# The reciprocal root of a LayerNorm's variance with tokens on partitions, four columns wide

### What is the reference?

```python
h = tok(x)                                   # patch embedding and two window-attention blocks
h = concatenate([h, txt], axis=1)            # (16, 3168, 64)
h = h + attn(_layernorm(h))                  # LayerNorm, GRU in both directions, gate, out projection
h = h + ffn(_layernorm(h))                   # 8 experts, top 2, GELU

def _layernorm(x, axis=-1, eps=1e-05):
    m = mean(x); v = var(x)                  # over the 64 channels of a token
    return (x - m) / sqrt(v + eps)
```

### What was edited?

The variance product takes the squares as weights and two columns of `mean` as moving data, twice: the result has the 128 tokens of a column half on partitions, and four columns (two column halves, two batch halves). Copies, guess and both Newton rounds work on 128x4; both rounds now stand in step 19 % 16. ScalarE then spreads the four columns to 4 x 64, TensorE turns them back in two 128x128 transposes in the second half of bank `B`, and ScalarE copies them to `rs`. The normalizing product is one step later, the copy of the routing weights (`AT_CT`) too, and the guess is one step earlier. The order of GpSimd's stages is otherwise kept.

```diff
-AT_DIFFER, AT_VAR, AT_GUESS, AT_NEWTON, AT_RESCALE, AT_NEWTON_2, AT_NORM = 5, 18, 19, 19, 23, 24, 26
+AT_DIFFER, AT_VAR, AT_GUESS, AT_NEWTON, AT_WIDEN, AT_RSTD, AT_KEEP_RSTD, AT_NORM = 5, 18, 18, 19, 23, 24, 26, 27
-AT_TURN, AT_CT, AT_SPLIT, AT_B2 = 40, 42, 43, 48
+AT_TURN, AT_CT, AT_SPLIT, AT_B2 = 40, 43, 43, 48
...
-        vs = [mb(f"vs{k}", [128, 2 * IT * HB]) for k in (0, 1)]
+        var, nw, guess, *vs = (mb(k, [128, 4]) for k in ("var", "nw", "guess", "vs0", "vs1"))
+        wide_rs = mb("wide_rs", [128, 4, C])
...
-                    mm(A_[:, 0:TW], mean[:], sq[:]).then_inc(on["var_ready"], 1)
+                    for c in (0, 1):
+                        last = mm(A_[:, 2 * c:2 * c + 2], sq[:, 128 * c:128 * c + 128], mean[:, 0:128:C])
+                    last.then_inc(on["var_ready"], 1)
+                n = due(i, AT_RSTD, j)
+                if n is not None:
+                    pe.wait_ge(on["widened"], n + 1)
+                    pe.wait_ge(on["cen_kept"], n + 1)
+                    for c in (0, 1):
+                        last = nc.tensor.transpose(B_[:, TW + 128 * c:TW + 128 * c + 128],
+                                                   wide_rs[:, 2 * c:2 * c + 2].rearrange("p a c -> p (a c)"), ident[:])
+                    last.then_inc(on["rstd_ready"], 1)
...
-                    A(var[:], A_[:, 0:TW], ACT.Identity, bias=eps[:]).then_inc(on["var_kept"], 1)
+                    A(var[:], A_[:, 0:4], ACT.Identity, bias=eps[:]).then_inc(on["var_kept"], 1)
...
-                    A(vs[0][:], var[:], ACT.Copy, scale=FIRST_NEWTON[0]).then_inc(on["var_scaled"], 1)
-                n = due(i, AT_RESCALE, j)
-                if n is not None:
-                    A(vs[1][:], var[:], ACT.Copy, scale=NEWTON[0] * HSCALE).then_inc(on["var_rescaled"], 1)
+                    A(vs[0][:], var[:], ACT.Copy, scale=FIRST_NEWTON[0])
+                    A(vs[1][:], var[:], ACT.Copy, scale=NEWTON[0] * HSCALE).then_inc(on["var_scaled"], 1)
+                n = due(i, AT_KEEP_RSTD, j)
+                if n is not None:
+                    act.wait_ge(on["rstd_ready"], n + 1)
...
+                    A(rs[:], B_[:, TW:2 * TW], ACT.Copy).then_inc(on["rstd_kept"], 1)
...
+                n = due(i, AT_WIDEN, j)
+                if n is not None:
+                    act.wait_ge(on["newton"], n * 8 + 8)
...
+                    A(wide_rs[:], guess[:].unsqueeze(2).broadcast_to([128, 4, C]), ACT.Copy).then_inc(on["widened"], 1)
...
-                    V.tensor_scalar(rs[:].bitcast(I32), var[:].bitcast(I32), -0.5, MAGIC, ALU.mult, ALU.add).then_inc(on["guessed"], 1)
+                    V.tensor_scalar(guess[:].bitcast(I32), var[:].bitcast(I32), -0.5, MAGIC, ALU.mult, ALU.add).then_inc(on["guessed"], 1)
...
-                for k, at in enumerate((AT_NEWTON, AT_NEWTON_2)):
-                    n = due(i, at, j)
-                    if n is not None:
-                        if k == 0:
-                            pool.wait_ge(on["guessed"], n + 1)
-                        pool.wait_ge(on[("var_scaled", "var_rescaled")[k]], n + 1)
+                n = due(i, AT_NEWTON, j)
+                if n is not None:
+                    pool.wait_ge(on["guessed"], n + 1)
+                    pool.wait_ge(on["var_scaled"], n + 1)
+                    for k in (0, 1):
...
-                        P.tensor_tensor(nw[:], rs[:], rs[:], ALU.mult).then_inc(on["newton"], 1)
+                        P.tensor_tensor(nw[:], guess[:], guess[:], ALU.mult).then_inc(on["newton"], 1)
...
                 n = due(i, AT_NORM, j)
...
                     pool.wait_ge(on["cen_kept"], n + 1)
+                    pool.wait_ge(on["rstd_kept"], n + 1)
```

More of the change, by code:

```diff
@@ L895, in recur @@
         eps, newton = mb("eps", [128, 1]), mb("newton", [128, 2])
-        vs = [mb(f"vs{k}", [128, 2 * IT * HB]) for k in (0, 1)]
+        var, nw, guess, *vs = (mb(k, [128, 4]) for k in ("var", "nw", "guess", "vs0", "vs1"))
+        wide_rs = mb("wide_rs", [128, 4, C])
         b1 = mb("b1", [128, NP])
         fw, rv, res = mb("fw", [128, 2, IT, HB]), mb("rv", [128, 2, IT, HB]), mb("res", [128, 2, IT * HB])
-        gate, dif, both, mix, sq, cen, var, rs, nw = (mb(k, [128, 2 * IT * HB]) for k in ("gate", "dif", "both", "mix", "sq", "cen", "var", "rs", "nw"))
+        gate, dif, both, mix, sq, cen, rs = (mb(k, [128, 2 * IT * HB]) for k in ("gate", "dif", "both", "mix", "sq", "cen", "rs"))
         xn, base, h2 = ([mb(f"{k}{u}", [128, 2 * IT * HB]) for u in (0, 1)] for k in ("xn", "base", "h2"))
@@ L928, in recur @@
         shifted, loaded, stored = sem("m_shifted"), sem("m_loaded"), sem("m_stored")
-        names = ("gate_done gated differ parted blended mixed summed centered squared cen_kept var_ready var_kept var_scaled var_rescaled guessed newton normed rounded halved based routed "
+        names = ("gate_done gated differ parted blended mixed summed centered squared cen_kept var_ready var_kept var_scaled guessed newton widened rstd_ready rstd_kept normed rounded halved based routed "
                  "logits_kept beat_ready beat_upper leads ranks_4 ranks_2 rank_ready chosen_ready kept sum_4 sum_2 kept_sum less_other shared comb_part comb_ready comb_t "
@@ L1253, in mixture @@
                         act.wait_ge(on["newton"], n * 8)
-                    A(vs[0][:], var[:], ACT.Copy, scale=FIRST_NEWTON[0]).then_inc(on["var_scaled"], 1)
-                n = due(i, AT_RESCALE, j)
+                    A(vs[0][:], var[:], ACT.Copy, scale=FIRST_NEWTON[0])
+                    A(vs[1][:], var[:], ACT.Copy, scale=NEWTON[0] * HSCALE).then_inc(on["var_scaled"], 1)
+                n = due(i, AT_KEEP_RSTD, j)
                 if n is not None:
-                    A(vs[1][:], var[:], ACT.Copy, scale=NEWTON[0] * HSCALE).then_inc(on["var_rescaled"], 1)
+                    act.wait_ge(on["rstd_ready"], n + 1)
+                    if not (isinstance(n, int) and n == 0):
+                        act.wait_ge(on["rounded"], n)
+                        act.wait_ge(on["comb_t"], n)
+                    A(rs[:], B_[:, TW:2 * TW], ACT.Copy).then_inc(on["rstd_kept"], 1)
                 n = due(i, AT_SHARE, j)
@@ L1274, in mixture @@
                     A(cen[:], B_[:, 0:TW], ACT.Copy).then_inc(on["cen_kept"], 1)
+                n = due(i, AT_WIDEN, j)
+                if n is not None:
+                    act.wait_ge(on["newton"], n * 8 + 8)
+                    if not (isinstance(n, int) and n == 0):
+                        act.wait_ge(on["rstd_ready"], n)
+                    A(wide_rs[:], guess[:].unsqueeze(2).broadcast_to([128, 4, C]), ACT.Copy).then_inc(on["widened"], 1)
                 n = due(i, AT_CT, j)
@@ L1424, in mixture @@
                     if not (isinstance(n, int) and n == 0):
-                        dve.wait_ge(on["rounded"], n)
-                    V.tensor_scalar(rs[:].bitcast(I32), var[:].bitcast(I32), -0.5, MAGIC, ALU.mult, ALU.add).then_inc(on["guessed"], 1)
+                        dve.wait_ge(on["widened"], n)
+                    V.tensor_scalar(guess[:].bitcast(I32), var[:].bitcast(I32), -0.5, MAGIC, ALU.mult, ALU.add).then_inc(on["guessed"], 1)
                 n = due(i, AT_RANK, j)
@@ L1536, in mixture @@
                         pool.wait_ge(on["newton"], c + 2)
-                        P.tensor_tensor(nw[:], nw[:], newton[:, k:1 + k].broadcast_to([128, TW]), ALU.add).then_inc(on["newton"], 1)
+                        P.tensor_tensor(nw[:], nw[:], newton[:, k:1 + k].broadcast_to([128, 4]), ALU.add).then_inc(on["newton"], 1)
                         pool.wait_ge(on["newton"], c + 3)
-                        P.tensor_tensor(rs[:], rs[:], nw[:], ALU.mult).then_inc(on["newton"], 1)
+                        P.tensor_tensor(guess[:], guess[:], nw[:], ALU.mult).then_inc(on["newton"], 1)
                         pool.wait_ge(on["newton"], c + 4)
```

### What did one profiled run look like?

How to read it: one execution, slowest core, us unless ns; L and a number is a source line. 1 busy time by engine, 2 the same in 40 slices (tenths; PEclk the granted TensorE clock), 3 DMA queues, 4 the chain that set the end, 5 groups by cost and what they waited for, 6 DMA issues and landing times.

```text
span 9136.0 us, 304193 instructions
## 1 busy us (share of the span) xinstructions
PE 7585.4 (83%) x108937; PEld 4814.0 (53%) x108937; DVE 6705.7 (73%) x30668; ACT 5230.8 (57%) x15394; POOL 3130.1 (34%) x3998
## 2 busy tenths in 40 slices
PE   7888888888888546777777777789999999999998
PEld 4555554455555213444444444456666666666665
DVE  6777776777777556666666666678888888888886
ACT  6777777677777554444444444445555555555554
POOL 4555554555555100000000000034444444444444
PEclk9999999999999765555555555555555555555555
DMA  0000000000000241000000000011111111111110
GB/s 22 12 13 12 13 12 16 14 21 19 19 19 20 77 129 45 11 10 11 10 11 10 11 10 11 10 24 25 25 25 25 25 24 25 25 25 25 24 25 22
DMA packets 610239, 208.46 MB, mean 23 GB/s; under 512 B 426976, under 2 KB 609424, under 8 KB 609696
## 3 DMA queue, kind: packets, MB, share of 16 engines
q1 hardware_dynamic: 609824, 202.09, 8.9%
HBM read 98.30 MB, written 103.55 MB: 22 GB/s over the span
## 4 chain that ended last, share of the span: by engine, by line
PE 39%; DVE 15%; ACT 5%; issue 3%; POOL 0%; DMA 0%; SPq 0%; DVEq 0%; POOLq 0%; ACTq 0%
PE g_G L1070 28%; DVE g_pre_n L1356 5%; ACT g_rz L1236 5%; PE m_A L1137 4%; PE m_Y L1137 4%; DVE g_zh L1365 3%; DVE g_zh L1362 2%; DVE g_zn L1370 2%; DVE g_zn L1368 1%; PE m_U L1137 1%; PE m_B L1137 1%; DVE g_zh L1363 1%; DVE g_zn L1367 1%; PE m_W L1137 1%; DVE m_hm L1460 0%
## 5 line engine op out<-in xcount | busy, mean ns | idle before, releaser
L1070 PE MATMUL g_G<-g_zh,g_wz 128*128 128x16 f16 (+1 forms) x28503 | 1625.9, 184 | 716.3 <-DVE g_zh L1362 612.3
L1236 ACT ACTIVATE g_rz<-g_G 128x32 f32<-128x32 f32 x3168 | 633.2, 200 | 2681.3 <-PE g_G L1070 2675.4
L1070 PEld LDWEIGHTS g_G<-g_zh,g_wz 128*128 128x128 f16 x28503 | 1328.7, 110 | 1555.2 <-DVE g_zh L1362 1211.0
L1070 PE MATMUL g_G<-g_zn,g_wh 128*128 128x16 f16 (+1 forms) x28503 | 1587.4, 181 | 129.7 <-DVE g_zn L1370 106.4
L1356 DVE TENSOR_TENSOR_SCAN g_pre_n<-g_rz,g_G 128x32 f32<-128x32 f32 x3168 | 700.0, 221 | 1188.2 <-ACT g_rz L1236 1163.3
L1070 PEld LDWEIGHTS g_G<-g_zn,g_wh 128*128 128x128 f16 x28503 | 1187.1, 105 | 277.2 <-DVE g_zn L1370 163.0
L484 POOL TENSOR_TENSOR s<-s,mx 128x784 f32<-128x784 f32 x512 | 866.4, 1692 | 945.7 <-DVE mx L568 917.1
L1517 POOL TENSOR_TENSOR m_dif<-m_fw,m_rv 128x128 f32<-128x128 f32 x198 | 89.8, 453 | 2947.7 <-DMA m_rv<-hist 2932.0
L1238 ACT ACTIVATE g_omz<-g_rz,g_half_s 128x16 f32<-128x16 f32 x3168 | 974.6, 308 | 103.7 <-ACT g_rz L1236 0.6
L1070 PE MATMUL g_G<-g_x,g_wi 128*128 128x128 f16 x3564 | 979.9, 330 | 0.0
L491 POOL TENSOR_TENSOR pn<-ex,rc 128x784 f32<-128x784 f32 x512 | 771.5, 1507 | 467.9 <-DVE rc L576 467.9
(11 more groups left out here) (230 smaller groups left out, 14467.3 us busy)
## 6 DMA issues: line engine op xcount, KB each, us to landing
hist<-g_h SPq DMA_DIRECT2D x396, 64.0 KB, 2.0
m_res<-resid SPq DMA_DIRECT2D x198, 64.0 KB, 1.9
m_rv<-hist SPq DMA_DIRECT2D x396, 32.0 KB, 2.0
m_fw<-hist SPq DMA_DIRECT2D x396, 32.0 KB, 2.0
out<-m_y SPq DMA_DIRECT2D x198, 64.0 KB, 1.6
tok<-xo SPq DMA_DIRECT2D x64, 196.0 KB, 2.0
b_x<-tok SPq DMA_DIRECT2D x56, 224.0 KB, 3.1
resid<-b_res SPq DMA_DIRECT2D x56, 224.0 KB, 2.0
```

What stands on the lines that cost most here:

```text
L1070: return nc.tensor.matmul(dst, a, b, start=start, stop=True, skip_group_check=True)
L1236: A(rz[:, :, :, 1], RZ[u][:, :, j, :], ACT.Tanh, scale=0.5 * unscale).then_inc(rz_ready, 1)
```

### How fast was the old version?

| | |
|---|---|
| time, median of 3 (lowest to highest) | 9145.3 us (9139.25 to 9149.15) |
| profiled execution: its own time, its span | 9137.85 us, 9136.0 us |
| busy: PE, DVE, ACT, POOL | 83%, 73%, 57%, 34% |
| recurrence alone, 4000 to 5000 us | 647 steps; PE busy 754.39 us, granted clock 0.50 |
| beside the mixture, 6500 to 8500 us | 1009 steps; PE busy 1849.32, DVE 1662.32, ACT 1043.38, POOL 953.21 us, granted clock 0.56 |

### What was expected?

The recurrence's chain of TensorE, ScalarE and VectorE was taken as the bound, slowed by the mixture. A net gain of 0.8 us x 99 tiles = 79 us, rounded up to 85 for the shorter guess, gave 9060 us, range 8995 to 9110.

### What happened to the run time?

New time over old: 0.9837, so faster.

The changed kernel takes 8996.75 us (median of 4 runs, 8985.99 to 9003.67) against 9145.25 us, now also of four runs: a ratio of 0.9837, 95% interval 0.982 to 0.9854. The gain is 148.5 us, 1.50 us for each of the 99 tiles; 85 us were forecast, and the time lies 1.75 us inside the lower edge of the stated range.

A forecast was written before the change was run, and what follows sets the result against it.

The forecast's parts named there:

- the one that was named: GpSimd's Newton instructions on 256 columns, about 0.74 us each, stretch VectorE's 16-column subtractions; on four columns they take 203 ns.
- Three quarters of the 1.56 us a tile: VectorE's four subtractions during the Newton rounds: 2.26 us less 4 x 0.175 is lost chain time; 1.15 us credited.
- The normalizing product moves a step later: On GpSimd: the product was to hold VectorE in the later step instead; no separate size was given.
- The two transposes no longer fit the gap of a step: On TensorE, beside the routing weights' transposes: two of 128 columns, about 0.34 us each, charged 0.35 us a tile.
- The variance product counts as nothing: On TensorE: it shrinks to two columns but loads weights twice, so no gain or loss was counted.
- The way in which it would end slower: Stretched subtractions only hid a full TensorE: no gain, transposes cost 0.3 us a tile, 9175 us; slower had chance 0.04.
- the 0.8 us a tile that was summed up: Net gain per tile: 1.15 us credited on VectorE less 0.35 us charged for the transposes, over 99 tiles.

### Why the prediction had the direction right and the size too small

The main cause of the gain is the one that was named: GpSimd's eight Newton instructions on 256 columns held VectorE's 16-column instructions, which the recurrence waits for. With GpSimd's Newton instructions alone cut to four columns the kernel before went from 9139.8 to 8958.4 us; with those of the changed kernel alone put back to 256 columns it went from 8996.8 to 9220.8 us. Steps are counted below from one start of the recurrence's first ScalarE instruction to the next, 16 to a tile, the one with `m_gate` being step 6.

- *Three quarters of the 1.56 us a tile by which four subtractions were stretched count, 1.15 us, as TensorE was late as well.* About right for the changed kernel: steps 4 and 8, which held the two rounds, lost 0.49 and 0.54 us, 1.03 us together. Some 0.2 us of it came in an unforeseen way: step 8, once VectorE no longer held it, took 1.54 us instead of 2.17 in the third of the tiles whose granted clock was high there. What was not seen is that narrowing can be worth more: alone, with the rounds left apart, it gave 181.4 us over 99 tiles, 1.83 us, as shorter rounds also bring GpSimd's next instructions forward. The four differences behind the first round started earlier, and step 5 lost 0.44 us; the normalizing product behind the second left step 9, which lost 0.36 us.
- *The normalizing product moves a step later and stalls VectorE there instead.* Wrong, by 0.36 us a tile. It now starts when ScalarE has copied the turned roots (at 7026.64 us in the changed kernel) and ends at 7027.38 us: behind the start of one step's last subtraction (7026.48 us) and ahead of the next step's first (7027.70 us). From 6500 to 8500 us none of its 66 instances overlaps a stretched VectorE instruction of the recurrence (one over 250 ns); before, 43 of 63 stretched the step's first subtraction. Its old step, 9, went from 1.90 to 1.54 us. Moved alone, by a wait, it took the kernel before from 9139.8 to 9098.7 us.
- *The two transposes no longer fit the gap of a step and cost 0.35 us a tile, 35 us.* Wrong. With them the step at whose start they lie takes 1.54 us, that of the recurrence alone; leaving them out gave 5 us, not told apart from nothing.
- *The variance product counts as nothing.* It was worth a little: its step went from 1.68 to 1.55 us, 0.13 us a tile.
- What the prediction did not see at all is that both rounds now stand in one step. With narrow rounds and the later normalizing product, the rounds apart gave 8930.1 us, the rounds together 9034.2 us: eight short instructions in a row push the differences into step 5. In the changed kernel that step takes 2.25 us, against 1.86 with the rounds apart and 2.49 with them together and all else as before. Of the 104 us lost, the rest of the change wins back 37 (51 by the ratios to the kernel before on the same chip). By the steps this lies in step 5 (0.24 us a tile), step 8 (0.18, by the clock) and step 2 (0.13, the variance product); how the first two divide among the shorter variance product, the narrow copies and the earlier start of the rounds was not measured.
- The way in which it would end slower, that the stretched subtractions only hid a full TensorE, did not come: TensorE's busy time in 6500 to 8500 us went from 1849 to 1894 us of 2000, and the steps still got shorter. Its price did not follow from its own words either: two transposes of 0.34 us at nearly their whole cost are 0.68 us a tile, not 0.3.

One loss was charged that isn't there (0.35 us), and the gain of the later product was not seen (0.36 us): together they are about what lies between the 0.8 us a tile that was summed up and the 1.50 measured. That the time stayed inside the stated range, by 1.75 us, is luck: the one loss that was missed, from the rounds standing together, worked against these two. The kernel before with narrow rounds apart and the later product, at 8930.1 us, lies below the range.

### What carries over to other kernels?

Where two engines hold each other, a short instruction on the chain pays for the length of the other engine's instruction, so cut that one even if its engine is mostly idle (GpSimd was busy for 34% of the span before). Then ask where the freed engine's next instructions will land: the same eight narrow instructions were worth 104 us more or less by their place in the loop. A step whose duration equals that of the bare recurrence can have room: here it took two transposes, and leaving them out gained nothing that could be told from noise.

### What did the runs show of the hardware?

VectorE's hold by GpSimd depends on the operands. In the kernel before the scan (`g_pre_n`), one of whose inputs lies in PSUM, took 221 ns on average with GpSimd idle (4000 to 5000 us) and 221 ns beside the mixture (6500 to 8500 us); the 365 of these that started while a GpSimd instruction of over 400 ns ran took 222 ns at most. The subtraction of two SBUF tiles (L1365) went from 175 to 331 ns on average, and the 341 that started so took 638 ns on average, 441 at least.

```profile
L1356 DVE TENSOR_TENSOR_SCAN g_pre_n<-g_rz,g_G 128x32 f32<-128x32 f32 x647 | 143.0, 221 | 314.8 <-ACT g_rz L1236 314.8
...
L1356 DVE TENSOR_TENSOR_SCAN g_pre_n<-g_rz,g_G 128x32 f32<-128x32 f32 x1008 | 222.6, 221 | 256.9 <-ACT g_rz L1236 239.9
```

The Trainium skill, SBUF — State Buffer, section "Who interferes with whom", says that a VectorE instruction with two inputs in SBUF contends with a GpSimd instruction that reads SBUF, that the ports they share are an exclusive lock, and that the order of issue decides who blocks. The trace agrees: in the kernel whose Newton instructions were put back to 256 columns, a subtraction that takes 175 ns alone took 0.68 us beside a GpSimd instruction of 0.72 us that had begun 0.07 us earlier, and ended 0.03 us after it.

Unexpected was how strongly single steps follow TensorE's granted clock. The step that held the second Newton round before is step 8, counted as above. Two stretches of the changed kernel that are step 8 of two tiles (span, then busy us of PE, PEld, DVE, ACT, POOL with counts, granted clock, DMA share, GB/s):

```profile
7082.53:7084.72 2.19, 2.19 (x28) 1.32 (x27) 1.41 (x9) 1.15 (x5) 0.00 (x0) 0.50 0.14 30
7143.44:7144.98 1.54, 1.54 (x29) 1.10 (x28) 1.24 (x9) 1.09 (x4) 0.00 (x0) 1.00 0.16 34
```

The same work, with TensorE busy throughout, take 2.19 us at the lower level (1.2 GHz) and 1.54 us at the higher (2.4 GHz). In the changed kernel step 8 had a granted clock over 0.9 in 31 of 95 tiles; in the kernel before with narrow rounds apart and the later normalizing product in 69 of 96, and with its rounds together it had 0.53 on average. So the place of GpSimd's rounds, which lengthened step 5, came back as TensorE time three steps later. Why the clock rose in one tile and not in the next, these runs don't show.
